# Graph attention, eight heads: the four transposes of a step, in one block or between the step's other matmuls

## The chip, the cores and the metric

The kernel runs on one core of one Trainium2 chip. The metric is the device time of one execution in microseconds (us); a verdict compares medians of several executions.

## The reference

Four graph layers over `x` (16 batches, 512 nodes, 64 features), each followed by a residual sum and a layer norm. The change touches the second alone, and of it only the part for the eight heads (`_L1_gnn_ref`, `gat_layer` under `vmap`):

```python
def gat_layer(x, graph, W, b):
    h = x @ W
    s = jnp.einsum('bnd,bmd->bnm', h, h) * graph
    s = jnp.where(s == 0.0, NEG_INF, s)
    a = jax.nn.softmax(s, axis=2)
    return jnp.einsum('bnm,bmd->bnd', a, h) + b
...
heads = jax.vmap(lambda W, b: gat_layer(flow_x, graph, W, b))(Wh, bh)   # 8 heads, HID = 128
cat = jnp.moveaxis(heads, 0, 2).reshape(B, N, H * D)
x = jax.nn.leaky_relu(cat, negative_slope=0.01)
out = gat_layer(x, graph, W_out, b_out)
```

## The kernel before

The program is written by hand for each engine, with semaphores between them. One function, `attention(ph)`, exists for each engine and runs three times, for the phases `heads`, `outer` and `last`. The phase `heads` has 128 units (a batch with a head), run as 64 pairs (`i`); a unit (`u` = 0 or 1 in its pair) has four steps (`t` = 0 to 3), one for each 128 rows of the 512 x 512 scores, so a pair has eight steps (`k`) and the phase 512. Most pairs run in a hardware loop of two pairs a turn (`iterations`).

What a step does for tile `n`, and what it does for older tiles:

- TensorE: the score tile, two matmuls of 512 columns (L808 with the high half `hr` of the stationary operand, L809 with the low half `hl`) into bank 0 or 1. Then four transposes, 128 x 128 each (L702, called from the loop over `m` at L835), of the probabilities `pr` of the tile three steps back (`LAG = 3`), into bank 2 or 3; the last of them releases ScalarE's copy. Then the product of attention and features for an older unit: L871 (fp32, which the trace shows as two records), L873, L874 and L875, 256 columns each, into bank 6 or 7. At `t` = 1 two matmuls (L791, L792) make the hidden features of the next unit, at `t` = 2 four small ones (L909, eight records) the product with the output weights, at `t` = 3 four matmuls (L847, L849) the biased node features of the next unit, behind a wait for ScalarE's `hr`.
- VectorE: masks the scores and takes the row maximum (L1120, reads the bank), multiplies the exponentials (L1143: `pr` from `sc`, `cc` and `ex`, all in SBUF), takes the low half of a transposed tile at `t` = 1 and 2 (L1152), and the unit's smaller work (L1132, L1173, L1179, L1184).
- GpSimd: the negated maximum `ng` (L388), a flag `cc` (L390), and one long operation in each step: G (L397) at `t` = 0, `hb_lo` (L403) at `t` = 1, `hl` of the next unit (L411) at `t` = 2, `wm_lo` (L424) at `t` = 3 of the even unit.
- ScalarE, strictly in this order in a step: the copy of the transposed tile out of its bank (L602 or L606), at `t` = 2 the copies `hf` and `hr` of the next unit's hidden features (L572, L574), at `t` = 1 `hb_hi` (L613), the exponential of the step's tile (L636). At `t` = 3 `rel` (L585) comes first.

Every engine issues in program order, and a wait holds what is behind it. TensorE's L808 at `t` = 0 waits for `hl`, which GpSimd makes from `hr`, which ScalarE makes at `t` = 2 behind the copy of that step's transposed tile. Ahead of the four transposes TensorE waits for three semaphores: `P` (VectorE's L1143 of that tile), `PT` (ScalarE's copy out of the same bank two steps ago) and, for two tiles of each unit, `PT_lo` (VectorE's L1152 from that bank).

Of the kernel before, what the change touches and what calls it, by code (L numbers as in the profile page):

```python
# [12 lines left out]
P = 128  # L13
# [3 lines left out]
T = N // P  # L17
# [5 lines left out]
LAG = 3  # L23
# [3 lines left out]
def value_wait(engine, semaphore, value):  # L27

    if not (isinstance(value, int) and value <= 0):
        engine.wait_ge(semaphore, value)  # L30


def exists(index, total):

    return 0 <= index < total if isinstance(index, int) else True


def gnn_stack_program(nc, x, adj, iv, W1, b1, W2, b2, Wh, bh, Wo, bo, W_l2, W_l3, a_l3, bias_l3, out):
    with ExitStack() as ctx:
# [67 lines left out]
        pr = sb("pr", [P, 4, N])  # L107
# [32 lines left out]
        banks = [ctx.enter_context(nc.psum_tensor(f"bank{i}", [P, N], F32)) for i in range(8)]  # L140
# [112 lines left out]
        heads = AttentionPhase("heads", B * HEADS, HID)  # L253
# [446 lines left out]
        def _(pe):  # L700
            def transpose(to, of, parts=P):
                return pe.transpose(to, of, ident[0:parts, 0:parts])  # L702
# [3 lines left out]
            for mt in range(T):  # L706
                for t in range(T):
                    mm = transpose(banks[mt][:, t * P:(t + 1) * P], A[:, t, mt * P:(mt + 1) * P])
# [3 lines left out]
            for h in range(HEADS):  # L712
                mm = transpose(banks[5 + h // 4][:, h % 4 * P:(h % 4 + 1) * P],
                               wm_raw[:, h // 2, h % 2 * HID:(h % 2 + 1) * HID])
                if h % 4 == 3:
                    mm.then_inc(s_whT_pe, 1)
            for h in range(HEADS):
# [3 lines left out]
                mm = pe.matmul(banks[(7, 5)[h // 4]][:, h % 4 * P:(h % 4 + 1) * P], w, w, start=True, stop=True)  # L721
# [3 lines left out]
            for j in range(4):  # L725
                mm = transpose(banks[4][:, j * D:(j + 1) * D], w_dup[:, j, :, :].rearrange("p c k -> p (c k)"), D)
# [16 lines left out]
            for i in range(B // 2 // SLOTS):  # L743
                for g in range(GROUPS0):
                    step = (g - 1) % 4
                    for s in range(SLOTS):
                        bank = banks[2 * s + g % 2]
                        value_wait(pe, s_l0_ev[s], GROUPS0 * i + g)
                        if g == 0:
                            for t in range(T):  # L750
                                c = (SLOTS * i + s) * 2 * D
                                mm = transpose(bank[:, t * P:(t + 1) * P], V[:, t, c:c + 2 * D])
                        elif step == 0:
# [3 lines left out]
                            mm = split_product(bank, s)  # L757
                        elif step == 1:
                            pe.matmul(bank[:, :], w_bd[:, 0, :], vT_sb[s], start=True, stop=False)
                            mm = pe.matmul(bank[:, :], w_bd[:, 1, :], eT_sb[s], start=False, stop=True)  # L760
                        elif step == 2:
                            mm = pe.matmul(bank[:, :], w_bd[:, 2, :], hT_sb[s], start=True, stop=True)
                        else:
                            for t in range(T):
                                mm = transpose(bank[:, t * P:(t + 1) * P], vT_sb[s][:, t * P:(t + 1) * P])
# [19 lines left out]
            def attention(ph):  # L785
                kd = ph.k

                def hidden(i, u, q, hi, lo):
# [2 lines left out]
                    pe.matmul(banks[4][:, :], hi, xt, start=True, stop=False)  # L791
                    pe.matmul(banks[4][:, :], lo, xt, start=False, stop=True).then_inc(ph.h_pe, 1)  # L792

                def body(i, p):
                    for k in range(8):
                        u, t = k // T, k % T
                        q, n = 2 * i + u, 8 * i + k
                        other = (u + 1) % 2
                        if ph.kind != "last" and exists(n, ph.tiles):


                            value_wait(pe, ph.hr, q + 1)
                            value_wait(pe, ph.hl, q + 1)
                            value_wait(pe, ph.mx, n - 1)
                            tile = slice(t * P, (t + 1) * P)
                            if ph.kind == "heads":
                                xt = XT[:, bass.ds(batch_of(ph, i, u) * N, N)]
                                pe.matmul(banks[k % 2][:, :], hr[:, u, tile], xt, start=True, stop=False)  # L808
                                pe.matmul(banks[k % 2][:, :], hl[:, u, tile], xt, start=False, stop=True)\  # L809
                                  .then_inc(ph.S, 1)  # L810
                            else:
                                value_wait(pe, ph.hh, q + 1)
                                pe.matmul(banks[k % 2][:, :], hl[:, u, tile], hr[:, u, :], start=True, stop=False)  # L813
                                pe.matmul(banks[k % 2][:, :], hr[D:2 * D, u, tile], hl[D:2 * D, u, :],  # L814
                                          start=False, stop=True).then_inc(ph.S, 1)
                        if t == 2 and ph.kind == "last" and exists(q + 1, ph.units):
# [4 lines left out]
                            for m in range(T):  # L821
# [1 line left out]
                                          a_src[:, :], start=True, stop=True)  # L823
                            pe.matmul(banks[other][:, :], a_dst_bc[:, :], hf[0:D, other, :],  # L824
                                      start=True, stop=True).then_inc(ph.es_pe, 1)
                        if exists(n - LAG, ph.tiles):

                            kp = (k - LAG) % 8
                            value_wait(pe, ph.E if ph.kind == "last" else ph.P, n - LAG + 1)
                            value_wait(pe, ph.PT, n - LAG - 1)  # L830
                            if ph.kind == "heads" and kp % T < 2:

                                value_wait(pe, ph.PT_lo, 2 * (q if t == 3 else q - 1) + kp % T - 1)
                            for m in range(T):
                                mm = transpose(banks[2 + kp % 2][:, m * P:(m + 1) * P],  # L835
                                               pr[:, kp % 4, m * P:(m + 1) * P])
                            mm.then_inc(ph.T, 1)
                        if t == 3 and ph.kind == "heads" and exists(q + 1, ph.units):


                            w, first = (p, 2) if u == 0 else (1 - p, 0)
                            value_wait(pe, ph.hr, q + 2)
                            value_wait(pe, ph.xs, i + 1 + u)
                            for m in range(2):
                                node = xs[:, (first + m) * P:(first + m + 1) * P]
                                to = banks[4][:, m * 2 * HID:(m + 1) * 2 * HID]
                                pe.matmul(to, node, wm_hi[w][:, 0:2, :].rearrange("p k o -> p (k o)"),  # L847
                                          start=True, stop=False)
                                mm = pe.matmul(to, node, wm_lo[w][:, 0:2, :].rearrange("p k o -> p (k o)"),  # L849
                                               start=False, stop=True)  # L850
                            mm.then_inc(ph.hn_pe, 1)
                        qa, slot, part = (q - 1, other, 0) if t == 3 else (q - 2, u, t + 1)
                        if exists(qa, ph.units):

                            if part == 0:
                                value_wait(pe, ph.PT, 4 * qa + 4)
                                value_wait(pe, ph.hb, 2 * (i + u) if ph.kind == "heads" else qa + 1)
                                value_wait(pe, ph.z, qa - 1)
                            if ph.kind == "heads":
                                if part == 0:  # L860
                                    value_wait(pe, ph.PT_lo, 2 * qa + 2)

                                    value_wait(pe, ph.hb_hi, 2 * (i + u))
                                    value_wait(pe, ph.hb_lo, 2 * (i + u))

                                left, right = banks[6 + slot][:, 0:N // 2], banks[6 + slot][:, N // 2:N]

                                hs = 2 * p if (u, part) == (1, 0) else 2 * (1 - p) + slot
                                high, low = hb_hi[:, hs, part, :], hb_lo[:, hs, part, :]

                                pe.matmul(left, hb_heads[:, hs, part, :], pT_left[:, slot, part, :],  # L871
                                          start=(part == 0), stop=False)
                                pe.matmul(right, high, pT_hi[:, slot, part, :], start=False, stop=False)  # L873
                                pe.matmul(right, high, pT_lo[:, slot, part, :], start=False, stop=False)  # L874
                                mm = pe.matmul(right, low, pT_hi[:, slot, part, :], start=False,  # L875
                                               stop=(part == T - 1))
                            else:
                                for m in range(T):
                                    mm = pe.matmul(banks[6 + slot][:, part * D:(part + 1) * D],  # L879
                                                   pT[:, slot, m, part * P:(part + 1) * P], hb[:, slot, m, 0:D],  # L880
                                                   start=(m == 0), stop=(m == T - 1))
                            if part == T - 1:
                                mm.then_inc(ph.AV, 1)
                        if t == (1 if ph.kind == "heads" else 0) and exists(q + 1, ph.units):
# [6 lines left out]
                            elif ph.kind == "outer":  # L891
# [3 lines left out]
                                for m in range(T):  # L895
                                    mm = transpose(banks[4][:, m * P:(m + 1) * P],
                                                   g_st[:, m, :, :].rearrange("p c d -> p (c d)"))
# [5 lines left out]
                        if t == 2 and ph.kind == "heads" and exists(q - 3, ph.units):  # L903
# [4 lines left out]
                            for m in range(T):  # L908
                                mm = pe.matmul(banks[5][:, m * D:(m + 1) * D], z[:, m * P:(m + 1) * P],  # L909
                                               wo_slot[other][:, :], start=True, stop=True)  # L910
# [367 lines left out]
```

## Time and profile before

| | us |
|---|---|
| median of 3 executions | 1826.28 |
| lowest, highest | 1819.12, 1834.73 |
| span of the profiled execution | 1819.9 |
| TensorE busy | 1691.4 |
| its weight loads busy | 1433.4 |
| VectorE busy | 1541.7 |
| ScalarE busy | 1269.0 |
| GpSimd busy | 1027.9 |

The span of the profiled execution is that from its first instruction to its last. A matmul's end in the trace is modelled, and it overlaps the next one; what a matmul costs is read from the distance of two starts. `PE` is TensorE's matmuls, `PEld` its weight loads, `DVE` VectorE, `ACT` ScalarE, `POOL` GpSimd. Lines are those of the kernel's file before the change. In a timeline row, neighbours of one kind are merged (x4) and the time is from the first start to the last end.

### The profile page before, as it was taken

How to read it: one execution, taken by the hardware profiler on the slowest of the kernel's cores; microseconds unless marked ns; L12 is line 12 of the kernel's file. 1: busy time of each engine (PE TensorE's matmuls, PEld its weight loads, DVE VectorE, ACT ScalarE, POOL GpSimd, SP SyncE). 2: the span in 40 equal slices, each digit the busy share in tenths (PEclk: the TensorE clock that was granted, in tenths of full speed). 3: DMA queues.
4: the chain of work that ended last, by engine and by line, in shares of the span. 5: the costliest groups of instructions: out<-in, count | busy, mean ns of one | idle time of the engine just before them, and what ended most of it. 6: DMA issues, size and time to landing. Idle time of an engine off the chain costs nothing. (4 is left out here: it accounts for less than half of the span.)

```text
span 1819.9 us, 41965 instructions
## 1 busy us (share of the span) xinstructions
PE 1691.4 (93%) x10300; PEld 1433.4 (79%) x10300; DVE 1541.7 (85%) x3847; ACT 1269.0 (70%) x2305; POOL 1027.9 (56%) x1769
## 2 busy tenths in 40 slices
PE   6998699999999999999999999999998996779993
PEld 5665588888888888888888888888885775658883
DVE  3245699999999999999999999999985888946766
ACT  3222788888888787888888888888765674367762
POOL 1102577777777777777777777777754552321100
PEclk9999799999999999999999999999996998867776
DMA  7000000000000000000000000000000000000002
GB/s 136 1 1 0 4 14 9 13 9 13 9 13 9 13 9 13 11 10 12 9 12 9 13 9 13 9 13 9 13 8 1 1 1 1 1 0 1 1 1 47
DMA packets 56102, 21.39 MB, mean 12 GB/s; under 512 B 46320, under 2 KB 55536, under 8 KB 56048
## 3 DMA queue, kind: packets, MB, share of 16 engines
q1 hardware_dynamic: 54064, 20.07, 5.0%
q10 hardware_dynamic: 1984, 0.66, 0.2%
q8 instruction: 26, 0.43, 0.1%
q14 instruction: 28, 0.23, 0.0%
HBM read 18.62 MB, written 2.10 MB: 11 GB/s over the span
## 5 line engine op out<-in xcount | busy, mean ns | idle before, releaser
L388 POOL TENSOR_SCALAR ng<-mx 128x1 f32<-128x1 f32 x640 | 317.8, 497 | 482.1 <-DVE mx L1120 462.5
L636 ACT ACTIVATE ex<-sc,ng 128x512 f32<-128x512 f32 x576 | 419.2, 728 | 238.5 <-POOL ng L388 238.5
L1143 DVE SCALAR_TENSOR_TENSOR pr<-sc,cc,ex 128x512 f32<-128x512 f32 x576 | 525.5, 912 | 1.6 <-ACT ex L636 1.1
L1120 DVE CUSTOM_DVE_ANT_0 sc<-bank,A 128x512 f32<-128x512 f32 x576 | 393.4, 683 | 52.0 <-PE bank L814 36.6
L702 PE MATMUL bank<-ident,pr 128*128 128x128 f32 x2560 | 405.1, 283 | 0.7 <-DVE v_lo_all L1152 0.6
L702 PEld LDWEIGHTS bank<-ident,pr 128*128 128x128 f32 x2560 | 322.9, 145 | 103.2 <-issue 28.2
L871 PE MATMUL bank<-pT 128*128 128x256 f32 x1024 | 306.4, 381 | 1.1 <-DVE v_lo_all L1152 1.0
L606 ACT COPY pT<-bank 128x512 f32<-128x512 f32 x384 | 227.0, 591 | 67.4 <-PE bank L702 60.3
L873 PE MATMUL bank<-v_hi_all,x_st_all 128*128 128x256 f32 x512 | 240.3, 469 | 0.0
L808 PE MATMUL bank<-XT,hr 128*128 (+1 forms) x512 | 223.8, 437 | 11.6 <-issue 8.4
L809 PE MATMUL bank<-XT,hl 128*128 (+1 forms) x512 | 202.8, 396 | 0.0
L411 POOL TENSOR_TENSOR hl<-hf,hr 128x512 fp32r<-128x512 f32 x144 | 185.5, 1288 | 23.6 <-ACT hr L574 7.5
L1152 DVE TENSOR_TENSOR v_lo_all<-bank,v_hi_all 128x512 fp32r<-128x512 f32 x256 | 174.6, 682 | 1.1 <-ACT v_hi_all L602 1.1
L403 POOL TENSOR_TENSOR hb_lo<-pT,x_st_all 128x512 fp32r<-128x512 f32 x128 | 163.9, 1280 | 0.0
L871 PEld LDWEIGHTS bank<-pT 128*128 128x128 f32 x1024 | 154.8, 190 | 1.8 <-issue 1.4
L879 PE MATMUL bank<-hb,pT 128*128 128x64 f32 x1024 | 149.2, 298 | 0.0
L879 PEld LDWEIGHTS bank<-hb,pT 128*128 128x128 f32 x1024 | 147.0, 222 | 0.0
L602 ACT CAST v_hi_all<-bank 128x512 fp32r<-128x512 f32 x256 | 145.3, 568 | 1.3 <-PE bank L702 1.1
L874 PE MATMUL bank<-v_lo_all,x_st_all 128*128 128x256 f32 x512 | 144.3, 282 | 0.0
L875 PE MATMUL bank<-v_hi_all,hb_lo 128*128 128x256 f32 x512 | 143.9, 281 | 0.0
L397 POOL TENSOR_TENSOR G<-G,share 128x256 f32 (+1 forms) x128 | 125.5, 980 | 9.3 <-DVE share L1173 9.3
L909 PE MATMUL bank<-wo_slot,z 128*128 128x64 f32 x1024 | 128.1, 268 | 1.1 <-DVE z L1184 1.1
(154 smaller groups left out, 3270.1 us busy)
## 6 DMA issues: line engine op xcount, KB each, us to landing
bb_pair<-in_L_gnn_bh_dram SPq DMA_DIRECT2D x64, 128.0 KB, 2.9
wo_slot<-in_L_gnn_W_out_dram SPq DMA_DIRECT2D x128, 32.0 KB, 1.9
G<-in_x_dram SPq DMA_DIRECT2D x4, 512.0 KB, 9.0
X<-in_x_dram SPq DMA_DIRECT2D x4, 512.0 KB, 6.9
out_dram<-X SPq DMA_DIRECT2D x16, 128.0 KB, 2.2
A<-in_adj_dram SPq DMA_DIRECT2D x4, 256.0 KB, 4.7
v_st_all<-in_L_gnn_Wh_dram ACTq DMA_DIRECT2D x4, 128.0 KB, 6.1
ex<-in_L_gnn_W_dram ACTq DMA_DIRECT2D x4, 32.0 KB, 7.5
```

Of the source, the lines that this page charges most:

```text
L388: pool.tensor_scalar(ng[:, slot], mx[:, slot], -1.0, None, ALU.mult).then_inc(ph.neg, 1)
L411: pool.tensor_tensor(hl[0:ph.k, other, :], hf[0:ph.k, other, :], hr[0:ph.k, other, :].bitcast(F32), ALU.subtract).then_inc(ph.hl, 1)
L606: act.copy(whole[:, kp // T, :, (kp % T) * P:(kp % T + 1) * P], tiles)\
L636: act.activation(ex[:, k % 4, :], sc[:, k % 4, :], ACT.Exp, bias=ng[:, k % 4:k % 4 + 1]).then_inc(ph.E, 1)
L702: return pe.transpose(to, of, ident[0:parts, 0:parts])
L808: pe.matmul(banks[k % 2][:, :], hr[:, u, tile], xt, start=True, stop=False)
L809: pe.matmul(banks[k % 2][:, :], hl[:, u, tile], xt, start=False, stop=True)\
L871: pe.matmul(left, hb_heads[:, hs, part, :], pT_left[:, slot, part, :], start=(part == 0), stop=False)
L873: pe.matmul(right, high, pT_hi[:, slot, part, :], start=False, stop=False)
L879: mm = pe.matmul(banks[6 + slot][:, part * D:(part + 1) * D], pT[:, slot, m, part * P:(part + 1) * P], hb[:, slot, m, 0:D], start=(m == 0) ...
L1120: dve.tensor_tensor_reduce(sc[:, k % 4, :], src, A[:, t, :], 1.0, LOWEST, ALU.mult, ALU.max, mx[:, k % 4:k % 4 + 1]).then_inc(ph.mx, 1)
L1143: dve.scalar_tensor_tensor(out=pr[:, kp % 4, :], in0=sc[:, kp % 4, :], scalar=cc[:, kp % 4:kp % 4 + 1], in1=ex[:, kp % 4, :], op0=ALU.not_ ...
```

## The change

In the phase `heads`, where the step has both a score tile and a tile to transpose (`spread`), the block of four transposes is taken apart. The first goes between L808 and L809, with the three waits ahead of it. At `t` = 0, 1 and 2 the other three go behind L871, L873 and L874. At `t` = 3 the second follows L809, and the third and fourth go behind L847 and L849 of the first pass of the loop over `m`, so behind the wait for `hr`. Where the matmuls that they would stand between don't exist (first and last units) they follow each other. The number of instructions, their operands and the banks are the same, and so is the code of the other engines and of the other phases.

```diff
+                def flip(kp, m):
+                    return transpose(banks[2 + kp % 2][:, m * P:(m + 1) * P], pr[:, kp % 4, m * P:(m + 1) * P])
...
                                 pe.matmul(banks[k % 2][:, :], hr[:, u, tile], xt, start=True, stop=False)
+                                if exists(n - LAG, ph.tiles):
+                                    kp = (k - LAG) % 8
+                                    value_wait(pe, ph.P, n - LAG + 1)
+                                    value_wait(pe, ph.PT, n - LAG - 1)
+                                    if kp % T < 2:
+                                        value_wait(pe, ph.PT_lo, 2 * (q if t == 3 else q - 1) + kp % T - 1)
+                                    flip(kp, 0)
                                 pe.matmul(banks[k % 2][:, :], hl[:, u, tile], xt, start=False, stop=True)\
                                   .then_inc(ph.S, 1)
...
-                        if exists(n - LAG, ph.tiles):
-                            kp = (k - LAG) % 8
+                        spread = ph.kind == "heads" and exists(n, ph.tiles) and exists(n - LAG, ph.tiles)
+                        kp = (k - LAG) % 8
+                        if exists(n - LAG, ph.tiles) and not spread:
...
                             for m in range(T):
-                                mm = transpose(banks[2 + kp % 2][:, m * P:(m + 1) * P],
-                                               pr[:, kp % 4, m * P:(m + 1) * P])
+                                mm = flip(kp, m)
                             mm.then_inc(ph.T, 1)
+                        if spread and t == 3:
+                            flip(kp, 1)
                         if t == 3 and ph.kind == "heads" and exists(q + 1, ph.units):
...
                                 pe.matmul(to, node, wm_hi[w][:, 0:2, :].rearrange("p k o -> p (k o)"),
                                           start=True, stop=False)
+                                if spread and m == 0:
+                                    flip(kp, 2)
                                 mm = pe.matmul(to, node, wm_lo[w][:, 0:2, :].rearrange("p k o -> p (k o)"),
                                                start=False, stop=True)
+                                if spread and m == 0:
+                                    flip(kp, 3).then_inc(ph.T, 1)
                             mm.then_inc(ph.hn_pe, 1)
...
                                 pe.matmul(left, hb_heads[:, hs, part, :], pT_left[:, slot, part, :],
                                           start=(part == 0), stop=False)
+                                if spread and t != 3:
+                                    flip(kp, 1)
                                 pe.matmul(right, high, pT_hi[:, slot, part, :], start=False, stop=False)
+                                if spread and t != 3:
+                                    flip(kp, 2)
                                 pe.matmul(right, high, pT_lo[:, slot, part, :], start=False, stop=False)
+                                if spread and t != 3:
+                                    flip(kp, 3).then_inc(ph.T, 1)
                                 mm = pe.matmul(right, low, pT_hi[:, slot, part, :], start=False,
                                                stop=(part == T - 1))
```

## Rows read from the trace of the kernel before

**Rows 1.** Windows: us; busy us of PE, PEld, DVE, ACT, POOL; clock; DMA. Heads.
```profile
240.00:1390.00 1150.00, 1129.86 (x7302) 990.60 (x7301) 1115.72 (x2769) 917.60 (x1634) 858.27 (x1450) 0.99 0.04 11
```

**Rows 2.** Timeline (start us, us, engine, line, operation, count), PE, even unit, t = 2.
```profile
817.71 0.39 PE L809 MATMUL bank<-XT,hl 128*128 x1
817.94 0.60 PE L702 MATMUL bank<-ident,pr 128*128 128x128 f32 x4
818.37 0.60 PE L871 MATMUL bank<-pT 128*128 128x256 f32 x2
...
818.93 0.28 PE L874 MATMUL bank<-v_lo_all,x_st_all 128*128 128x256 f32 x1
819.05 0.28 PE L875 MATMUL bank<-v_hi_all,hb_lo 128*128 128x256 f32 x1
```

**Rows 3.** Timeline of the weight loads (PEld) in the same step.
```profile
817.71 0.59 PEld L702 LDWEIGHTS bank<-ident,pr 128*128 128x128 f32 x4
818.27 0.30 PEld L871 LDWEIGHTS bank<-pT 128*128 128x128 f32 x2
```

**Rows 4.** Timeline of GpSimd (POOL): G, and hl of two following units.
```profile
806.85 0.73 POOL L397 TENSOR_TENSOR G<-G,share 128x256 f32 x1
...
811.85 1.29 POOL L411 TENSOR_TENSOR hl<-hf,hr 128x512 fp32r<-128x512 f32 x1 [0.15 <-ACT hr L574]
...
820.66 1.29 POOL L411 TENSOR_TENSOR hl<-hf,hr 128x512 fp32r<-128x512 f32 x1
```

**Rows 5.** Timeline of VectorE (DVE) in the same pair.
```profile
806.84 1.30 DVE L1143 SCALAR_TENSOR_TENSOR pr<-sc,cc,ex 128x512 f32<-128x512 f32 x1
...
816.20 0.74 DVE L1143 SCALAR_TENSOR_TENSOR pr<-sc,cc,ex 128x512 f32<-128x512 f32 x1
...
820.86 0.69 DVE L1120 CUSTOM_DVE_ANT_0 sc<-bank,A 128x512 f32<-128x512 f32 x1
821.48 1.03 DVE L1143 SCALAR_TENSOR_TENSOR pr<-sc,cc,ex 128x512 f32<-128x512 f32 x1
```

**Rows 6.** Timeline of ScalarE (ACT) in the same pair.
```profile
805.35 0.59 ACT L606 COPY pT<-bank 128x512 f32<-128x512 f32 x1
...
809.53 0.72 ACT L636 ACTIVATE ex<-sc,ng 128x512 f32<-128x512 f32 x1 [1.06 <-POOL ng L388]
810.16 0.57 ACT L602 CAST v_hi_all<-bank 128x512 fp32r<-128x512 f32 x1
...
814.81 0.59 ACT L606 COPY pT<-bank 128x512 f32<-128x512 f32 x1 [0.28 <-PE bank L702]
...
816.25 0.72 ACT L636 ACTIVATE ex<-sc,ng 128x512 f32<-128x512 f32 x1 [0.85 <-POOL ng L388]
...
818.34 0.72 ACT L636 ACTIVATE ex<-sc,ng 128x512 f32<-128x512 f32 x1 [0.38 <-POOL ng L388]
818.97 0.57 ACT L602 CAST v_hi_all<-bank 128x512 fp32r<-128x512 f32 x1
819.44 0.59 ACT L572 COPY hf<-bank 128x512 f32<-128x512 f32 x1
819.92 0.60 ACT L574 CAST hr<-bank 128x512 fp32r<-128x512 f32 x1
```

**Rows 7.** Timeline of TensorE (PE) in other steps of the same pair.
```profile
804.72 0.60 PE L702 MATMUL bank<-ident,pr 128*128 128x128 f32 x4
...
808.57 0.60 PE L702 MATMUL bank<-ident,pr 128*128 128x128 f32 x4
...
811.75 0.39 PE L847 MATMUL bank<-wm_hi,xs 128*128 128x256 f32 x1
...
813.53 0.50 PE L808 MATMUL bank<-XT,hr 128*128 x1 [0.25 <-issue]
...
814.10 0.60 PE L702 MATMUL bank<-ident,pr 128*128 128x128 f32 x4
...
820.29 0.39 PE L809 MATMUL bank<-XT,hl 128*128 x1
```

More of the change, by code:

```diff
@@ L848, in body @@
                                           start=True, stop=False)
+                                if spread and m == 0:
+                                    flip(kp, 2)
                                 mm = pe.matmul(to, node, wm_lo[w][:, 0:2, :].rearrange("p k o -> p (k o)"),
                                                start=False, stop=True)
+                                if spread and m == 0:
+                                    flip(kp, 3).then_inc(ph.T, 1)
                             mm.then_inc(ph.hn_pe, 1)
+                        elif spread and t == 3:
+                            flip(kp, 2)
+                            flip(kp, 3).then_inc(ph.T, 1)
+                        if spread and t != 3 and not exists(q - 2, ph.units):
+                            for m in range(1, T):
+                                mm = flip(kp, m)
+                            mm.then_inc(ph.T, 1)
                         qa, slot, part = (q - 1, other, 0) if t == 3 else (q - 2, u, t + 1)
@@ L872, in body @@
                                           start=(part == 0), stop=False)
+                                if spread and t != 3:
+                                    flip(kp, 1)
                                 pe.matmul(right, high, pT_hi[:, slot, part, :], start=False, stop=False)
+                                if spread and t != 3:
+                                    flip(kp, 2)
                                 pe.matmul(right, high, pT_lo[:, slot, part, :], start=False, stop=False)
+                                if spread and t != 3:
+                                    flip(kp, 3).then_inc(ph.T, 1)
                                 mm = pe.matmul(right, low, pT_hi[:, slot, part, :], start=False,
```

## The prediction

> **What bounds the kernel now.** I read the busy shares by stage first. In the heads' stretch TensorE is busy for 1130 of 1150 us and VectorE for 1116 [rows 1], at a granted clock of 0.99, so the full one of the two levels. Both look full; the shares don't say which one sets the pace, so the timeline of one pair has to.
>
> VectorE's "busy" holds waiting. Its L1143 takes 0.74 us where no long operation of GpSimd is ahead of it and 1.30 or 1.03 us in other places of the same pair [rows 5]. The 1.30 one starts with GpSimd's G (806.85 to 807.58) [rows 4] and ends at 808.14, 0.56 behind it; the 1.03 one starts at 821.48, inside GpSimd's `hl` (820.66 to 821.95), and ends at 822.51, again 0.56 behind it [rows 4, 5]. So L1143 stands until GpSimd's long operation is over, and then runs.
>
> That closes a ring that sets the pace of both units of the pair. GpSimd ends `hl` (813.14); TensorE's next L808 (813.53) and VectorE's L1143 go by that end; VectorE's maximum gives GpSimd's `ng`, that ScalarE's exponential (818.34, after an idle time that `ng` ended); behind it ScalarE does the copy of the transposed tile (818.97), `hf` (819.44), `hr` (819.92 to 820.52), and behind that GpSimd does the next `hl` (820.66 to 821.95) [rows 4, 6, 7]. From `hl` to `hl` this half takes 8.81 us. The ring runs through VectorE, GpSimd and ScalarE. TensorE is beside it: from 813.53 on its matmuls follow each other without a stop, and what they release is, today, there before the ring asks for it.
>
> **What a transpose costs, in a block and spread.** In the block the transposes start at 817.94 and the next matmul at 818.37: 0.43 us for four, 0.108 each; the 512-column matmul ahead of them takes 0.23 (817.71 to 817.94) [rows 2]. The load for L871 starts at 818.27 [rows 3], which is where the fourth transpose starts (818.37 less 0.11), and the first transpose's load starts at 817.71, with the start of L809 [rows 2, 3]. So a load begins when the matmul ahead of it begins, one deep, and the next matmul follows it 0.108 later at the least. The first transpose had its load done well ahead, under L809, and it still holds the engine for the same 0.108. Putting another matmul in front of a transpose hides a load that isn't what it pays for. I take 0.108 for a spread transpose too, so TensorE's sum over a step doesn't change.
>
> From both sides: the neighbours of 256 columns cost 0.12 (818.93 to 819.05), so 0.12 is the upper end for a transpose with such a load behind it; the lower end is half of its row, 0.054, if what holds it in the block were the neighbour's load and not its stream. The trace has no transpose between two long matmuls, and the row nearest to one is the fourth of the block, with L871 of 0.22 a record behind it, at 0.108 as well; hence my value.
>
> The Trainium skill, "TensorE: Matmul & The Clock Gate", section "Back-to-back issue gap", has a sustained stream of loads and matmuls of 128 columns at about 81 ns each, with weight loads pulled ahead under running matmuls. By that rule the eleven transposes that count below would take 0.30 us less and the sum would be nothing instead of 0.32 us a pair. The trace has 0.108 for each of them today, so by that rule this trace disagrees.
>
> **What moves, part by part.** (1) The first transpose ahead of L809: each score tile is complete 0.11 later. The smallest room is at L1120 of 820.86: its scores are there at 820.68 [rows 5, 7], so it starts about 0.1 later. Behind it is the L1143 that stands until `hl` ends at 821.95 anyway: cost nothing while that cover is there, 0.11 a pair without it.
>
> (2) The other three behind L871, L873 and L874. The last transpose of the block, which releases ScalarE's copy, moves back by those three matmuls, 818.37 to 819.05: **0.68 us**, at `t` = 0, 1 and 2. Who is late? Today the copy starts 0.03 after the block's end where it is only just in time (805.32 to 805.35) and 0.11 after it where ScalarE stood for it (814.70 to 814.81) [rows 6, 7].
> At `t` = 0 both copies come about 0.7 later. Behind them stand exponentials that wait for `ng` later still: the copy of 814.81 moves to 815.5 and ends near 816.1, and the exponential behind it starts at 816.25 after an idle time of 0.85 that `ng` ended [rows 6]. Covered.
> At `t` = 2 of the odd unit the block ends at 809.17, so 809.85 after; the copy isn't before 810.16, because the exponential ahead of it waited 1.06 for `ng` [rows 6, 7]. Covered with 0.2 to 0.3 to spare.
> At `t` = 2 of the even unit the block ends at 818.54, after the change at 819.22. The copy can start at 819.25 to 819.33; today it starts at 818.97 [rows 2, 6]. **0.28 to 0.36 us late, 0.32 in the middle.** ScalarE is in order, so `hf` and `hr` behind it are as late, then GpSimd's `hl`, then L808 of the next unit and VectorE's L1143. This lies on the ring, and nothing covers it.
>
> (3) At `t` = 3 the third and fourth transposes stand behind the wait for `hr`. L847 starts at 811.75, where TensorE was idle: the block of that step was through well ahead of it. Those two, 0.22, now come after the stall. The pause ahead of L808 at 813.53 (the idle time put down to issue, 0.25) takes them up [rows 7]. Nothing.
>
> (4) The waits for `P`, `PT` and `PT_lo` now hold L809 and all behind it. The tightest is `P` in the odd unit's `t` = 2: L1143 ends at 808.14 [rows 5]; L808 of that step starts two times 0.23 ahead of the block, 808.10 [rows 2, 7]. The transpose's load can begin at about 808.2, still under L808. Nothing, at most 0.1. Directly behind the wait for `hl` the engine's queue is empty, and a transpose that waits for three more semaphores may come late: from nothing to 0.23 (the whole of L808) in a unit.
>
> Sum: 0.32 us in each of 64 pairs, **20.5 us**. Against the profiled execution that is 1819.9 + 20.5 = 1840.4. The profiled one lies 6.4 below the median, so for the median 1826.3 + 20.5 = **1847 us**, 1.1% slower. The forecast's own ends are 0.28 x 62 = 17 us (1843) and (0.36 + 0.1) x 64 = 29 us (1856).
>
> **The rivals.**
> *No change.* A spread transpose is cheaper. TensorE runs from L808 (813.53) to the last transpose of `t` = 2 without a stop, and eleven transposes lie ahead of that one; 0.32 / 11 = 0.029 us off each is enough, that is 0.079 or less. Below that the ring through VectorE rules as today, so it ends at 1826 and not lower. For it: the fp32 transposes are the only block of equal short matmuls with equal loads. Against it: rows 2 and 3. By the 0.081 of the Trainium skill's page "TensorE: Matmul & The Clock Gate", section "Back-to-back issue gap", it would fall just short of the whole. An unseen slack of 0.3 in ScalarE's order would do the same.
> *Faster.* The tie of 806.84 and 806.85 [rows 4, 5]: GpSimd went first, L1143 took 1.30. In the even unit L1143 (816.20) came first and took 0.74. If the new timing lets GpSimd come 0.1 later in the odd unit too, VectorE gains 0.56 a pair; less the 0.32 it is 0.24 x 64 = 15 us, 1811. Against it: both hang on the same L1120, and the change moves nothing between them. It decides from about 0.1 us of shift.
> *Slower than that.* 0.32, and eleven transposes at 0.12 (0.13), and 0.23 behind the wait for `hl`: 0.68 a pair, 43 us, 1870. For it: every wait now stands inside the score pair. Against it: only one wait in eight is close.
>
> **How the numbers follow.** Forecast 0.48 (of it 0.10 at under 1%), no change 0.26, faster 0.12, slower than that 0.14. 1% (18 us) is about what a measurement of this kernel can tell from no change. Slower by over 1%: 0.38 + 0.14 = 0.52; within 1%: 0.26 + 0.10 = 0.36; faster 0.12. The range 1820 to 1870 holds no change (with the spread of its executions), the forecast and most of the third; outside are the faster case and a little above. The forecast's own range is 1843 to 1856.
>
> **What would show it.** Right: four starts of L702 apart, each still 0.108 to the next start (0.12 at most); the copies at `t` = 0 and at the even unit's `t` = 2 with an idle time ended by "PE bank L702"; `hf`, `hr`, `hl` of the even unit 0.3 later against the L411 before; half a pair 9.1 us from `hl` to `hl` instead of 8.81; the odd half as before. Wrong: transposes at under 0.08, or a copy at `t` = 2 that still starts right behind its exponential, or L1143 of the odd unit down to 0.74.

## The result and the profile after

| | us |
|---|---|
| after, median of 20 executions | 1840.62 |
| before, median of 20 executions | 1829.45 |
| ratio of after to before | 1.0109, 95% interval 1.0079 to 1.0138 |
| span of the profiled execution after | 1840.4 |
| the same before | 1819.9 |

The change makes the kernel about 1.1% slower. From profiled span to profiled span it is 20.5 us. The ratio is not the quotient of the two medians (1.006), because it leaves out the executions in the slower state, more than 1.5% above the fastest of the same kernel (four of the twenty after).

Where do the 20.5 us come from? GpSimd makes `hl` (L411) once for each of the 128 units of the heads. The view of that one line (minimum, median and maximum in ns, then the start of the first and of the last) gives the heads' stretch apart from the rest. Before:

```profile
L411 POOL TENSOR_TENSOR hl<-hf,hr x128: 1266/1290/1298, 204.9 to 1342.6; 128x512 fp32r<-128x512 f32 x128
```

After:

```profile
L411 POOL TENSOR_TENSOR hl<-hf,hr x128: 1267/1285/1294, 205.1 to 1364.5; 128x512 fp32r<-128x512 f32 x128
```

The stretch is 1137.7 us before and 1159.4 after, 21.7 more over 63.5 pairs, **0.34 us a pair**. The whole loss is there. The distances from one `hl` to the next (read from the starts of L411 between 500 and 1200 us) repeat with the hardware loop's two pairs. The even half is the distance from the `hl` made in the odd unit to the one made in the even unit: 8.67 and 8.81 before, 9.00 and 9.16 after. The odd half: 9.23 before, 9.23 after. A pair: 17.97 before, 18.31 after.

The heads are very even, and the phases behind them are not: their granted clock differs from execution to execution with the same code (0.85 of full speed between 1400 and 1750 us in the profile before, 0.78 to 0.87 in those of the experiments), and so does the time outside the heads' stretch, from 668 to 710 us. So ratios of few executions move by a per cent where the heads stay as they are. In the heads the granted clock is 0.99 or 1.00 in every profile. Below, the heads' stretch is given beside each ratio, and it decides. It is read from one profiled execution of each kernel; where an edit moved nothing (experiments 6 and 7) it came again within 0.6 us.

The timeline of TensorE in the even unit's `t` = 2, where [rows 2] had the block (lines are those of the kernel after: L812 and L820 are L808 and L809 of before, L895, L899, L902 and L905 are L871 to L875, L939 is L909):

```profile
811.56 0.40 PE L812 MATMUL bank<-XT,hr 128*128 x1
811.80 0.27 PE L702 MATMUL bank<-ident,pr 128*128 128x128 f32 x1
811.82 0.48 PE L820 MATMUL bank<-XT,hl 128*128 x1
812.14 0.59 PE L895 MATMUL bank<-pT 128*128 128x256 f32 x2
812.57 0.27 PE L702 MATMUL bank<-ident,pr 128*128 128x128 f32 x1
812.60 0.37 PE L899 MATMUL bank<-v_hi_all,x_st_all 128*128 128x256 f32 x1
812.80 0.27 PE L702 MATMUL bank<-ident,pr 128*128 128x128 f32 x1
812.83 0.37 PE L902 MATMUL bank<-v_lo_all,x_st_all 128*128 128x256 f32 x1
813.04 0.27 PE L702 MATMUL bank<-ident,pr 128*128 128x128 f32 x1
813.06 0.37 PE L905 MATMUL bank<-v_hi_all,hb_lo 128*128 128x256 f32 x1
813.26 1.00 PE L939 MATMUL bank<-wo_slot,z 128*128 128x64 f32 x8
```

A matmul behind a transpose is shown 0.03 after it, which is too early, so a transpose and its neighbour are read together: 812.57 to 812.80 to 813.04, 0.23 for a transpose and a matmul of 256 columns. In the block they were 0.11 and 0.12 [rows 2]. The first transpose with L820 takes 0.34 (811.80 to 812.14), again 0.11 and 0.23. Spread or not, a transpose costs the same within 0.01. What moved is the last one: 813.04, with only L905 of the product behind it, where the whole product was behind it before.

Over more steps a small difference shows. From the first to the third L812 of an even unit the changed kernel takes 3.99 us; experiment 2, which has its first two steps as before, takes 3.94, like the kernel before. After:

```profile
807.57 0.50 PE L812 MATMUL bank<-XT,hr 128*128 x1
...
811.56 0.40 PE L812 MATMUL bank<-XT,hr 128*128 x1
```

Experiment 2:

```profile
733.33 0.49 PE L812 MATMUL bank<-XT,hr 128*128 x1
...
737.27 0.39 PE L812 MATMUL bank<-XT,hr 128*128 x1
```

ScalarE behind it, from the timeline of the same execution, as [rows 6]:

```profile
809.55 0.59 ACT L606 COPY pT<-bank 128x512 f32<-128x512 f32 x1 [0.83 <-PE bank L702]
...
812.39 0.72 ACT L636 ACTIVATE ex<-sc,ng 128x512 f32<-128x512 f32 x1
813.34 0.59 ACT L602 CAST v_hi_all<-bank 128x512 fp32r<-128x512 f32 x1 [0.23 <-PE bank L702]
813.83 0.59 ACT L572 COPY hf<-bank 128x512 f32<-128x512 f32 x1
814.30 0.60 ACT L574 CAST hr<-bank 128x512 fp32r<-128x512 f32 x1
```

The copy starts 0.95 behind the start of its exponential, where it was 0.63 behind (818.34, 818.97), and the idle time ahead of it is ended by TensorE's transpose. TensorE itself stands for nothing between the end of `hl` (807.33) and that transpose: its L812 starts at 807.57 and its matmuls follow each other. So after the change the path of the even half goes from `hl` through three steps of TensorE to this copy. `hf` and `hr` follow in order. GpSimd waits in turn, and the two units of a pair differ (odd unit's `hl`, then the even unit's, then the odd one's; G of the odd unit between):

```profile
806.05 1.28 POOL L411 TENSOR_TENSOR hl<-hf,hr 128x512 fp32r<-128x512 f32 x1
...
815.05 1.29 POOL L411 TENSOR_TENSOR hl<-hf,hr 128x512 fp32r<-128x512 f32 x1 [0.48 <-ACT hr L574]
...
819.28 0.74 POOL L397 TENSOR_TENSOR G<-G,share 128x256 f32 x1
...
824.28 1.28 POOL L411 TENSOR_TENSOR hl<-hf,hr 128x512 fp32r<-128x512 f32 x1
```

806.05 to 815.05 is 9.00 (8.81 or 8.67 before), 815.05 to 824.28 is 9.23. And VectorE, as [rows 5] (L1173 is L1143 of before, L1150 is L1120):

```profile
815.08 0.69 DVE L1150 CUSTOM_DVE_ANT_0 sc<-bank,A 128x512 f32<-128x512 f32 x1
815.69 1.20 DVE L1173 SCALAR_TENSOR_TENSOR pr<-sc,cc,ex 128x512 f32<-128x512 f32 x1
...
819.26 1.30 DVE L1173 SCALAR_TENSOR_TENSOR pr<-sc,cc,ex 128x512 f32<-128x512 f32 x1
```

815.69 + 1.20 is 816.89, 0.55 behind the end of `hl` (816.34), as before. The list of waits between 500 and 1200 us (engine and line that waits, what it waits for: us in total, times, longest) has the new entries; the two copies (L606, L602) and `hl` are the change's; these are five of its lines:

```profile
ACT pT L606 <- PE bank L702: 62.6, 76, 1.0
ACT ex L636 <- POOL ng L388: 48.9, 95, 0.7
PEld bank L860 <- ACT hr L574: 31.3, 77, 0.5
POOL hl L411 <- ACT hr L574: 18.9, 39, 0.5
ACT v_hi_all L602 <- PE bank L702: 12.5, 59, 0.2
```

The largest of them, 62.6 us at L606, is not what costs, as experiment 1 shows: those are the copies at `t` = 0, with an exponential behind them that would have waited for `ng`. The loss goes by the smallest line, 12.5: some 9 of it (39 times 0.23) are the copies at `t` = 2 of the even unit, the rest copies at `t` = 1.

### The profile page after: what moved, and what is told of

Same layout as the page of the kernel before. It is cut to its first block, busy times and chain, and to the rows that moved or that the text cites. A ratio compares the mean times of both kernels' runs of the same rounds, so it can differ in the third digit from the quotient of the medians.

```text
span 1840.4 us, 41965 instructions
## 1 busy us (share of the span) xinstructions
PE 1709.0 (93%) x10300; PEld 1417.5 (77%) x10300; DVE 1555.8 (85%) x3847; ACT 1282.0 (70%) x2305; POOL 1028.3 (56%) x1769
## 4 chain that ended last, share of the span: by engine, by line
PE 55%; issue 17%; DVE 15%; ACT 7%; POOL 3%; DVEq 1%; SPq 1%; DMA 1%; ACTq 0%; POOLq 0%
PE bank L702 12%; PE bank L909 6%; PE bank L895 6%; PE bank L812 4%; PE bank L820 3%; PE bank L860 3%; PE bank L939 2%; POOL ng L388 2%; DVE sc L1150 2%; DVE pr L1173 2%; ACT v_hi_all L602 2%; ACT hf L572 2%; ACT hr L574 2%; DVE pT L1162 2%; PE bank L902 2%
## 5 line engine op out<-in xcount | busy, mean ns | idle before, releaser
L702 PE MATMUL bank<-ident,pr 128*128 128x128 f32 x2560 | 616.5, 282 | 1.1 <-DVE v_lo_all L1182 0.8
L1173 DVE SCALAR_TENSOR_TENSOR pr<-sc,cc,ex 128x512 f32<-128x512 f32 x576 | 537.9, 934 | 2.1 <-ACT ex L636 1.3
L1150 DVE CUSTOM_DVE_ANT_0 sc<-bank,A 128x512 f32<-128x512 f32 x576 | 393.2, 683 | 56.0 <-PE bank L825 33.1
L702 PEld LDWEIGHTS bank<-ident,pr 128*128 128x128 f32 x2560 | 354.5, 145 | 62.9 <-issue 27.6
L606 ACT COPY pT<-bank 128x512 f32<-128x512 f32 x384 | 227.4, 592 | 152.1 <-PE bank L702 152.0
L895 PE MATMUL bank<-pT 128*128 128x256 f32 x1024 | 304.5, 379 | 0.8 <-DVE v_lo_all L1182 0.7
L820 PE MATMUL bank<-XT,hl 128*128 (+1 forms) x512 | 245.5, 479 | 0.0
L812 PE MATMUL bank<-XT,hr 128*128 (+1 forms) x512 | 226.1, 442 | 1.6 <-issue 0.8
L411 POOL TENSOR_TENSOR hl<-hf,hr 128x512 fp32r<-128x512 f32 x144 | 184.9, 1284 | 45.1 <-ACT hr L574 35.5
L899 PE MATMUL bank<-v_hi_all,x_st_all 128*128 128x256 f32 x512 | 200.9, 392 | 0.0
L895 PEld LDWEIGHTS bank<-pT 128*128 128x128 f32 x1024 | 185.3, 190 | 17.4 <-issue 1.1
L902 PE MATMUL bank<-v_lo_all,x_st_all 128*128 128x256 f32 x512 | 176.2, 344 | 0.0
L905 PE MATMUL bank<-v_hi_all,hb_lo 128*128 128x256 f32 x512 | 175.3, 342 | 0.0
L602 ACT CAST v_hi_all<-bank 128x512 fp32r<-128x512 f32 x256 | 149.1, 582 | 26.6 <-PE bank L702 21.8
L909 PE MATMUL bank<-hb,pT 128*128 128x64 f32 x1024 | 147.8, 296 | 0.0
L909 PEld LDWEIGHTS bank<-hb,pT 128*128 128x128 f32 x1024 | 145.6, 220 | 0.0
L939 PE MATMUL bank<-wo_slot,z 128*128 128x64 f32 x1024 | 128.2, 268 | 1.1 <-DVE z L1214 1.1
```

The lines of the kernel that those rows point to most:

```text
L606: act.copy(whole[:, kp // T, :, (kp % T) * P:(kp % T + 1) * P], tiles)\
L1150: dve.tensor_tensor_reduce(sc[:, k % 4, :], src, A[:, t, :], 1.0, LOWEST, ALU.mult, ALU.max, mx[:, k % 4:k % 4 + 1]).then_inc(ph.mx, 1)
L1173: dve.scalar_tensor_tensor(out=pr[:, kp % 4, :], in0=sc[:, kp % 4, :], scalar=cc[:, kp % 4:kp % 4 + 1], in1=ex[:, kp % 4, :], op0=ALU.not_ ...
```

## The experiments

The theory: the last transpose at `t` = 2 of the even unit is too late for ScalarE, and through copy, `hf`, `hr` and `hl` that delay is added to the ring. Rivals: the waits and the later score tiles inside the score pair; a spread transpose that is dearer on TensorE; a switch between transposes and matmuls.

**1. The change without `t` = 2.**

```diff
-                                if exists(n - LAG, ph.tiles):
+                                if exists(n - LAG, ph.tiles) and t != 2:
...
-                        spread = ph.kind == "heads" and exists(n, ph.tiles) and exists(n - LAG, ph.tiles)
+                        spread = ph.kind == "heads" and exists(n, ph.tiles) and exists(n - LAG, ph.tiles) and t != 2
```

> The change as it is, but at t = 2 of both units the four transposes stay in their block behind L809. My theory (the ring of hl, with the late copy at t = 2 of the even unit as the only loss): the time of before, ratio 1.000, and 17.96 us from the hl (L411) of a pair to that of the next, as before (18.31 in the changed kernel). Rival 'the waits inside the score pair, or late score tiles, cost it': three quarters of the loss stay, ratio 1.008, 18.2 us a pair. Rival 'a spread transpose costs more on TensorE': the same three quarters.

Ratio 1.0021 (0.9968 to 1.0074), heads' stretch 1137.2 us, 17.95 a pair. Six of eight steps are still spread and nothing is lost, though their copies are as late as in the changed kernel: at `t` = 0 and also at `t` = 1, where an idle time of 0.15 to 0.18 ahead of L602 is ended by L702.

**2. `t` = 2 of the even unit alone.** In the same two places `(u, t) == (0, 2)` in place of `t != 2`.

> The kernel before, with the transposes spread at t = 2 of the even unit alone, one step of eight. My theory: the whole loss, ratio 1.010 to 1.012, 18.3 us a pair, with hf, hr and hl of that half 0.3 late and the other half as before. Rivals that spread the loss over all steps (waits, dearer transposes): an eighth of it, ratio 1.001, 18.0 us a pair.

Ratio 1.0105 (1.0038 to 1.0172), stretch 1156.7 (19.0 more than before, where the whole change has 21.7), 18.27 a pair; even half 8.96 and 9.10, odd half 9.23 and 9.24. One step of eight has seven eighths of the loss. The other 2.7 us fit the 0.05 us by which TensorE's first two steps of the even unit are longer when they are spread (3.99 and 3.94 above): 0.05 x 64 is 3.2. In experiment 1 the slack of the copy takes it up; in the changed kernel the slack is used. This last step is read from the traces and has no run of its own.

**3. Nothing spread, the block moved behind L874 there.**

```diff
+                            late = ph.kind == "heads" and (u, t) == (0, 2) and exists(q - 2, ph.units)
-                            for m in range(T):
+                            for m in range(0 if late else T):
...
-                            mm.then_inc(ph.T, 1)
+                            if not late:
+                                mm.then_inc(ph.T, 1)
...
+                                if (u, t) == (0, 2):
+                                    for m in range(T):
+                                        mm = transpose(banks[2 + kp % 2][:, m * P:(m + 1) * P],
+                                                       pr[:, kp % 4, m * P:(m + 1) * P])
+                                    mm.then_inc(ph.T, 1)
                                 mm = pe.matmul(right, low, pT_hi[:, slot, part, :], start=False,
```

> The kernel before, with the block of four moved whole behind L874 at t = 2 of the even unit, nothing spread, and every wait and L809 where they were. The last transpose then stands where the change has it. My theory (only the place of the last transpose counts): the whole loss, ratio 1.010 to 1.012, 18.3 us a pair. Rival 'it is the interleaving, a switch between transposes and matmuls or a wait between L808 and L809': none of it, ratio 1.000.

Ratio 1.0089 (1.0051 to 1.0128), stretch 1155.6, 18.25 a pair. The rows of ScalarE:

```profile
811.94 0.59 ACT L602 CAST v_hi_all<-bank 128x512 fp32r<-128x512 f32 x1 [0.17 <-PE bank L702]
812.42 0.59 ACT L572 COPY hf<-bank 128x512 f32<-128x512 f32 x1
812.90 0.60 ACT L574 CAST hr<-bank 128x512 fp32r<-128x512 f32 x1
```

An idle time again, 0.17 here and 0.23 in the changed kernel, ended by the same line, with the four transposes still in one block. Interleaving is not the cause; the place of the last one is.

**4. Only the first transpose, with its waits, inside the score pair.**

```diff
+                                if exists(n - LAG, ph.tiles):
+                                    kp = (k - LAG) % 8
+                                    value_wait(pe, ph.P, n - LAG + 1)
+                                    value_wait(pe, ph.PT, n - LAG - 1)
...
+                                    flip(kp, 0)
...
+                            begun = ph.kind == "heads" and exists(n, ph.tiles)
...
-                            for m in range(T):
+                            for m in range(1 if begun else 0, T):
```

> The first transpose with its three waits between L808 and L809 in every step, the other three in a block right behind L809. All score tiles are 0.11 later and all waits stand inside the score pair, but the last transpose is where it was before. My theory: nothing lost, ratio 0.998 to 1.002, 17.96 us a pair. Rival 'waits and late score tiles': the loss of the change, ratio 1.01.

Ratio 1.0018 (0.9967 to 1.0068), stretch 1137.1, 17.95 a pair. The waits and the later scores cost nothing by themselves.

**5. The dose: the block behind L871.** As 3, with the block right behind L871.

> As the run with the block behind L874, but behind L871 already: the last transpose is 0.44 us later than before instead of 0.67. My theory: the copy has a slack of 0.33 to 0.40 there, so 0.04 to 0.11 a pair is left, 3 to 7 us in all, ratio 1.002 to 1.004, 18.0 to 18.07 us a pair. A rival by which each us of delay counts from the first on: 0.44 / 0.67 of the loss of the change, ratio 1.007.

Stretch 1141.5, 3.8 more than before; 18.02 a pair, so 0.05 for a delay of 0.44, where 3 has 0.28 for 0.67. Between the two it is one for one (0.23 each), so the first 0.39 or so are free: the slack that was read as 0.32 to 0.40. The ratio is 0.9987 (0.9948 to 1.0026), below 1 with longer heads; the clock behind the heads is 0.87 in this profile, and 0.85 before.

**6 to 8. Nops ahead of G.** For the third rival of the prediction, the tie. Two more `nop`s in GpSimd's program ahead of G in the odd unit:

```diff
                             value_wait(pool, ph.share, q - 3)
                             after_wait()
+                            if u == 1:
+                                after_wait()
+                                after_wait()
```

In the kernel before:

> The kernel before with two more sequencer nops ahead of GpSimd's G (L397) in the odd unit alone. Tests the tie: there G and VectorE's L1143 start within 0.01 us of each other, G goes first and L1143 takes 1.30 us. If G comes 0.05 to 0.2 later, L1143 goes first and takes 0.74, and G takes 1.26 as in the even unit. Theory that the ring runs through VectorE with TensorE beside it (0.25 us of stall ahead of L847 in that half): 0.25 to 0.56 us a pair less, 16 to 36 us, ratio 0.980 to 0.991. If nops take no time on that queue, or the order doesn't hang on them: 1.000. If TensorE is the bound: 1.000, with L1143 shorter all the same.

In the changed kernel:

> The changed kernel with the same two nops ahead of G in the odd unit. The even half keeps its loss of 0.34 from the late copy; the odd half gains what it gains in the kernel before, so the ratio to before is that run's ratio plus 0.010 to 0.012. If the late copy were covered by the faster half, the ratio would be the same as that run's.

In the kernel of experiment 1:

> The change with t = 2 kept in its block, and the two nops ahead of G in the odd unit. My theory: as the kernel before with the nops, within 0.003, since the transposes at t = 0, 1 and 3 are covered. If their later release binds once the odd half is faster (its slack at t = 0 and 1 is 0.2 to 0.3), up to 0.2 us a pair more, ratio 0.007 above that run.

Ratios 1.0005 (0.9963 to 1.0047), 1.0088 (1.0052 to 1.0124) and 1.0033 (0.9986 to 1.0079); stretches 1137.7, 1158.8 and 1138.6; pairs 17.97, 18.29 and 17.95. The nops moved nothing: G of the odd unit starts at 807.19 with L1143 at 807.17 in the first of them, 0.02 apart (0.01 in the kernel before). Why the nops delay nothing isn't shown. So these three don't test the tie; they repeat the times of the kernels that they are made from.

**9 and 10. One spare column ahead of G.** Work for the engine in place of nops:

```diff
                             value_wait(pool, ph.share, q - 3)
                             after_wait()
+                            if u == 1:
+                                pool.memset(spare[:, :], 0.0)
```

> The kernel before, and GpSimd writes one spare column (128 x 1) ahead of G in the odd unit: work on the engine itself, where the nops were done by its queue well ahead and G did not move (hl to hl stayed at 17.97 us a pair). If G now comes 0.1 to 0.3 us later, VectorE's L1143 goes first and takes 0.74 instead of 1.30. Theory that the ring runs through that L1143: up to 0.56 us a pair less until TensorE or ScalarE binds (TensorE stands 0.25 in that half today), so 17.4 to 17.7 us a pair, ratio 0.980 to 0.992. If GpSimd's G holds L1143 even where it starts later, 17.97 or a little more, ratio 1.000 to 1.005.

> The changed kernel with the same spare column ahead of G in the odd unit. Even half: 9.00 and 9.16 us from hl to hl as in the changed kernel, since the late copy is not touched. Odd half: as much shorter than 9.23 as in the kernel before with the spare column, or less, since the transposes at t = 2 of the odd unit are late too and their slack there was 0.2 to 0.3. So the ratio is that run's plus 0.010 to 0.020.

Stretch 1138.9 in the kernel before with it, 17.99 a pair, and 1162.4 in the changed kernel with it. From the first:

```profile
826.91 0.10 POOL L398 MEMSET spare<- 128x1 f32 x1
826.96 0.73 POOL L400 TENSOR_TENSOR G<-G,share 128x256 f32 x1
```

```profile
826.91 1.33 DVE L1146 SCALAR_TENSOR_TENSOR pr<-sc,cc,ex 128x512 f32<-128x512 f32 x1
```

G starts 0.05 behind L1143 (here L1146) and still goes first. The heads lose a microsecond, so the gain that was expected didn't come. The ratio of the first, 0.9868 (0.9805 to 0.9932), rests on few executions and is not the heads'. That of the second is 1.0142 (1.0103 to 1.0180); its halves are 9.03 and 9.19 (even) and 9.26 (odd).

**11. `hf` and `hr` ahead of the late copy,** in the changed kernel, at `t` = 2 of the even unit:

```diff
+                        if t == 2 and u == 0 and ph.kind == "heads" and exists(q + 1, ph.units):
+                            next_features(q, other)
                         if exists(n - LAG, ph.tiles):
...
-                        if t == 2 and ph.kind == "heads" and exists(q + 1, ph.units):
+                        if t == 2 and u == 1 and ph.kind == "heads" and exists(q + 1, ph.units):
                             next_features(q, other)
```

> The changed kernel, with ScalarE's hf and hr ahead of the copy of the transposed tile at t = 2 of the even unit. The transposes stay as late as the change makes them; only hr no longer stands behind them. My theory (copy, hf, hr, hl is the path of the loss): the even half comes back to 8.7 to 8.9 us (9.00 and 9.16 in the changed kernel), 17.95 to 18.1 us a pair, ratio to before 0.999 to 1.005. The copy itself is then 0.6 to 1 us later still, and VectorE's L1152 (L1182 in the changed file) may stand for it by 0.3 to 0.4, part of it hidden behind hl. If TensorE or another user of the late tile made the loss: 18.3 or more, ratio 1.010 or more.

Stretch 1139.1, 17.98 a pair: 20.3 of the 21.7 us come back, with every transpose as late as the change puts it. (The ratio is 0.9872, 0.9822 to 0.9922. The heads aren't faster than before; in the profile the time outside them is 674.9 us, 7.3 less than before, at a clock of 0.87, which is 0.4%. The rest of the ratio stays unexplained, and it is not used here.) The halves came out otherwise than expected: even 8.49 and 8.63, odd 9.42. VectorE's rows show what changed:

```profile
803.19 0.90 DVE L1175 SCALAR_TENSOR_TENSOR pr<-sc,cc,ex 128x512 f32<-128x512 f32 x1
804.37 0.69 DVE L1184 TENSOR_TENSOR v_lo_all<-bank,v_hi_all 128x512 fp32r<-128x512 f32 x1 [0.27 <-ACT v_hi_all L604]
804.98 0.68 DVE L1152 CUSTOM_DVE_ANT_0 sc<-bank,A 128x512 f32<-128x512 f32 x1
805.59 0.75 DVE L1175 SCALAR_TENSOR_TENSOR pr<-sc,cc,ex 128x512 f32<-128x512 f32 x1
```

`hl` is early now and L1143 (L1175, the last row) no longer stands for it (0.75), but VectorE waited 0.27 for the copy that was put behind. The early `hl` makes the even half 0.18 shorter than before and the odd half 0.19 longer, since VectorE's pace is that of before. So this run shows that `hr` behind the copy was the way of the loss. It doesn't show that undoing the delay gives just 20.3 us: the new order takes a stall of 0.29 (1.03 less 0.74, [rows 5]) from VectorE that the kernel before has as well, and puts one of 0.27 in its place. The same order in the kernel before was not run.

**12. Four spare columns ahead of G, in the kernel before.**

```diff
+                            if u == 1:
+                                for s in range(4):
+                                    pool.memset(spare[:, s:s + 1], 0.0)
```

> The kernel before, and GpSimd writes four spare columns ahead of G in the odd unit. With one of them G still started 0.05 us behind L1143 there and still went first (1.33 us), while in the even unit it starts 0.09 behind and L1143 goes first (0.74). Four should put G 0.2 us or more behind. Theory that the odd half is set by that L1143: it takes 0.74, the odd half goes from 9.23 to 8.67 to 9.0 us, a pair to 17.4 to 17.75, 0.2 to 0.55 x 64 = 14 to 36 us less, ratio 0.980 to 0.992; this kernel would then be faster than both. Rival: G takes 1.25 instead of 0.73 and the ng behind it is as late as L1143 is early, so the odd half stays at 9.2 and the ratio at 1.000; or L1143 still stands for G however late that starts, 9.3 to 9.4 and a ratio of 1.005.

Ratio **0.9757** (0.9686 to 0.9828), median 1783.89 us (1829.34 for the kernel before beside it), faster than both kernels. GpSimd's and VectorE's timelines and the line of `hl`:

```profile
825.39 0.18 POOL L399 MEMSET spare<- 128x1 f32 x4
825.53 1.21 POOL L401 TENSOR_TENSOR G<-G,share 128x256 f32 x1
826.94 0.56 POOL L389 TENSOR_SCALAR ng<-mx 128x1 f32<-128x1 f32 x1 [0.21 <-DVE mx L1124]
```

```profile
825.39 0.74 DVE L1147 SCALAR_TENSOR_TENSOR pr<-sc,cc,ex 128x512 f32<-128x512 f32 x1
```

```profile
L415 POOL TENSOR_TENSOR hl<-hf,hr x128: 1276/1284/1297, 206.2 to 1309.3; 128x512 fp32r<-128x512 f32 x128
```

G starts 0.14 behind L1143, which goes first and takes 0.74 (1.30 before), and G takes 1.21 instead of 0.73 without anyone waiting for it: the next `ng` stands 0.21 for VectorE's maximum. The heads' stretch is 1103.1 us, 34.6 less than before; a pair takes 17.40, 0.57 less. Work was added, and the kernel is 1.9% faster by the heads alone. The four columns compute nothing. With the same matmuls in less time, TensorE was not what bound the kernel before. Now it is busy for 699.9 of the 700 us from 500 to 1200; whether it sets the pace here wasn't tested.

## Why the prediction was right, point by point

- *The ring.* VectorE, GpSimd and ScalarE set the pace of the kernel before, with TensorE beside them. Experiment 12 shows it from the VectorE side (0.56 less in one L1143, 0.57 less a pair), experiments 3 and 11 from the ScalarE side. After the change TensorE is no longer beside it in the even half: the copy waits for it, as part (2) of the prediction has it.
- *A spread transpose costs 0.108.* Shown by the starts after: 0.23 with a neighbour of 0.12, and the step from its L808 to its L909 is 1.70. The rival with cheaper transposes fell: "no change" at 0.079 or less didn't come. TensorE's sum is not quite unchanged, as the prediction took it: 0.05 more over two steps. What the 0.108 is made of isn't shown. In both orders a matmul with a weight load of its own follows each transpose, so the transpose's stream and its neighbour's load can't be told apart, and the prediction's sentence that the load isn't what it pays for stays an argument. The Trainium skill, "TensorE: Matmul & The Clock Gate", section "Back-to-back issue gap", has about 81 ns for each matmul of 128 columns in a sustained stream of loads and matmuls. These fp32 transposes don't run at it in either order.
- *The late copy, 0.28 to 0.36 us a pair.* The even half is 0.33 and 0.35 longer; the step alone makes 0.29 (experiments 2 and 3), and the rest is the 0.05 of the steps ahead of it. The slack of that copy is about 0.39 by the dose of experiments 3 and 5.
- *The covered parts.* Copies at `t` = 0 (0.83 of waiting and nothing lost) and `t` = 3 (both in experiment 1), `t` = 2 of the odd unit (odd half 9.23 as before), the waits and late scores (experiment 4): all nothing, as costed. The prediction names `t` = 1 among the steps whose last transpose moves back and then gives it no term; it cost nothing (experiment 1), but that was not worked out beforehand. The third rival's 0.68 a pair is excluded.
- *The tie.* G and L1143 of the odd unit stayed 0.02 apart (819.28, 819.26) and L1143 stayed at 1.30, as argued: both hang on the same L1120. The rival's price was right too (0.56, measured 0.57). Its threshold of about 0.1 us lies close: between 0.05 and 0.08 by the recorded starts.
- *The size.* 20.5 us were forecast between the profiled spans and 20.5 were measured; in the heads alone it is 21.7, and the time outside them is 1.2 less, so that the two agree to the tenth is luck. The base was the weak term: I raised the forecast by 6.4 from the profiled span to the median of three, and 1847 lies 6.4 above the 1840.6 measured. The medians of twenty differ by 11.2 only, less than the heads; the ratio, 1.1%, is 20 us of 1820. That the profiled span came out as the better base is luck as well, since an execution is as long as its clock behind the heads makes it.
- Nothing of the forecast's direction depended on the clock: in the heads it is 1.00 of full speed before and after.

## What to carry to other kernels

Before spreading or moving work on one engine, find which instruction of it releases another engine, and what that engine does next in order: here a copy of one tile stood in front of the inputs of the next unit, and 0.67 us of delay in one of eight steps was seven eighths of the cost, while as much delay at `t` = 0 and 1 cost nothing by itself. The longest new wait in the list was harmless and the smallest carried the loss, so follow each wait to who is behind it. And where two engines can only run one after the other, look at who goes first: a tie that falls the wrong way can be worth more than the change under study.

## What the runs showed of the hardware

- VectorE's L1143, with two inputs in SBUF, and GpSimd's long operations that read SBUF (G and `hl`) wait for each other to end. L1143 ended 0.55 or 0.56 after GpSimd's in every case above where it came second, and took 0.74 where it came first; then G took 1.21 to 1.26 instead of 0.73. The time that L1143 stands is shown as its busy time. The Trainium skill, "SBUF — State Buffer", section "Who interferes with whom", says that the shared port pair is an exclusive lock and that the order of issue decides; the traces agree that one waits for the other, and that who is first decides which. By the recorded starts, G at 0.01, 0.02 and 0.05 us behind L1143 still went first; at 0.08 (810.25 and 810.33 in the even unit after), 0.10 (816.20 and 816.30 before) and 0.14 it didn't. The recorded start is therefore not the moment that decides.
- Against L1143, two extra nops ahead of G moved it by 0.01 at most, one spare column by 0.04, four by 0.13.
- A transpose of 128 x 128 in fp32 took 0.11 us from its start to the next, in a block and between other matmuls.
- The rest of the kernel took 710 us where the granted clock from 1400 to 1750 us was 0.78 and 668 where it was 0.87, at the same code, while the heads' stretch, at 1.00, was 1137.7 in the kernel before and 1137.7 again with the nops that moved nothing.
